# Attention values and row sums of a head in one whole-array product, values beside ones, in a ring of key tiles

**Profile.** The page is one execution under the profiler, slowest core; times in us unless marked ns, Lnnn a source line. Parts: engine busy times, 40 slices in busy tenths (PEclk is TensorE's granted clock), DMA queues, the critical chain, the costliest instruction groups (busy, mean ns, idle before and its releaser), DMA issues.

```text
span 2320.0 us, 46576 instructions; the slowest of 8 cores (2288.4 to 2320.0 us)
## 1 busy us (share of the span) xinstructions
PE 2152.9 (93%) x14257; PEld 985.1 (42%) x14257; DVE 1590.1 (69%) x2327; ACT 1375.6 (59%) x2002; POOL 673.2 (29%) x1023
## 2 busy tenths in 40 slices
PE   2479999999999999989999999999999998999997
PEld 1234433344444344445554555444444443444443
DVE  4687789897887545588777877456556564665664
ACT  4566687887588889947776676645555551011010
POOL 8221111113111015658777687600000000111111
PEclk9687899999999999999999999999999999999998
DMA  5441447864344314555445456675332557656553
GB/s 181 111 131 65 146 133 219 245 208 116 95 117 132 107 43 150 159 153 166 131 145 153 139 153 178 177 242 168 114 127 82 186 205 246 194 185 212 193 188 134
DMA packets 165535, 361.28 MB, mean 156 GB/s; under 512 B 21968, under 2 KB 78304, under 8 KB 162352
## 3 DMA queue, kind: packets, MB, share of 16 engines
q1 hardware_dynamic: 149808, 306.38, 42.0%
q0 software_dynamic: 14400, 47.72, 7.1%
q10 hardware_dynamic: 1088, 4.20, 0.5%
HBM read 237.66 MB, written 124.78 MB: 156 GB/s over the span
## 4 chain that ended last, share of the span: by engine, by line
PE 73%; DVE 9%; issue 7%; ACT 5%; DMA 4%; POOL 1%; DVEq 0%; ACTq 0%; SPq 0%; POOLq 0%
PE ps L1082 15%; PE ps L1076 15%; PE ps L830 8%; PE ps L994 8%; PE ps L885 7%; PE ps L1011 7%; PE ps L1021 5%; PE ps L854 2%; ACT arena L1151 2%; PE ps L869 1%; PE ps L814 1%; PE ps L963 1%; DVE arena L1595 1%; PE ps L932 1%; DMA arena<-hd 1%
## 5 line engine op out<-in xcount | busy, mean ns | idle before, releaser
L1151 ACT ACTIVATE arena<-ps 128x1024 bf16<-128x1024 f32 (+2 forms) x768 | 722.9, 977 | 176.3 <-PE ps L994 143.8
L1871 POOL TENSOR_SCALAR_AFFINE_SELECT arena<-arena 128x256 bf16<-128x256 bf16 x512 | 254.4, 508 | 732.9 <-ACT arena L1151 732.3
L1748 DVE SCALAR_TENSOR_TENSOR arena<-ps,arena 128x512 f32<-128x512 f32 x416 | 281.8, 690 | 197.8 <-ACT arena L1334 129.3
L1076 PE MATMUL ps<-arena 128*128 128x512 f16 x1792 | 394.5, 380 | 4.9 <-ACT arena L1347 3.3
L1082 PE MATMUL ps<-arena 128*128 128x512 f16 x1792 | 390.3, 381 | 6.3 <-DMA arena<-wpjd 4.6
L1011 PE MATMUL ps<-arena 128*64 128x512 bf16 (+2 forms) x1984 | 302.9, 339 | 25.2 <-DVE arena L1554 16.4
L994 PE MATMUL ps<-arena 64*128 64x512 bf16 (+2 forms) x1984 | 270.4, 331 | 28.3 <-ACT arena L1151 24.4
L1021 PE MATMUL ps<-arena 128*64 128x512 bf16 (+3 forms) x1664 | 292.9, 364 | 0.0
L1082 PEld LDWEIGHTS ps<-arena 128*128 128x128 f16 x1792 | 175.5, 98 | 220.7 <-issue 12.1
L1076 PEld LDWEIGHTS ps<-arena 128*128 128x128 f16 x1792 | 172.6, 98 | 226.6 <-issue 26.8
L885 PE MATMUL ps<-arena 128*128 128x512 bf16 x1024 | 257.9, 386 | 4.5 <-DVE arena L1632 4.5
(11 more groups left out here) (153 smaller groups left out, 2646.8 us busy)
## 6 DMA issues: line engine op xcount, KB each, us to landing
arena<-W_fc SPq DMA_DIRECT2D x64, 512.0 KB, 4.5
arena<-W_proj SPq DMA_DIRECT2D x64, 512.0 KB, 5.1
hd<-arena SPq DMA_DIRECT2D x64, 512.0 KB, 3.3
arena<-hd SPq DMA_DIRECT2D x16, 2048.0 KB, 8.5
arena<-x SPq DMA_DIRECT2D x32, 512.0 KB, 5.3
arena<-x POOLq DMA_DIRECT2D x32, 512.0 KB, 5.8
out<-arena POOLq DMA_DIRECT2D x31, 512.0 KB, 6.5
arena<-wfcd SPq DMA_DIRECT2D x16, 896.0 KB, 8.7
```

Of the source, the lines that this page charges most:

```text
L1076: i = t.matmul(out_bank, wfc[g][:, j, k, :], x_moving(sp, j, k), start=(j < 4 and k == 0), stop=(k == 3), skip_group_check=(j >= 4))
L1151: s_.activation(ptb[n % N_PT][:, :, q0:q1], ps[:, 1024 * j:1024 * (j + 1)].rearrange("p (h q) -> p h q", h=2)[:, :, q0:q1], AF.Exp, scale= ...
L1748: v.scalar_tensor_tensor(dst, product_bank, 1.0, a, ALU.bypass, ALU.add).then_inc(sem_, 1)
L1871: i = p.affine_select(out=ap, in_=ap, pattern=[[0, 2], [1, 128]], compare_op=ALU.is_ge, fill=0.0, base=0, channel_multiplier=-1)
```

**Timings so far.**

| | before |
|---|---|
| time, median of 3 runs | 2345.74 us (2323.22 to 2375.98) |
| profiled execution: time, span of its slowest core | 2321.55 us, 2320.0 us |
| spans and mean granted clock over the 8 cores | 2288.4 to 2320.0 us, 0.965 to 0.984 |
| busy PE, DVE, ACT, POOL | 93%, 69%, 59%, 29% |
| 100 to 400 us: PE, DVE, ACT busy, clock | 277.88, 236.50, 218.28 us, 0.85 |
| 400 to 700 us | 289.64, 254.37, 237.03 us, 0.99 |
| 700 to 1000 us | 294.55, 177.20, 261.79 us, 0.99 |
| 1000 to 1300 us | 278.92, 238.59, 199.31 us, 0.98 |
| 1300 to 1492 us | 178.21, 134.14, 142.06 us, 0.98 |

**Reference program.**

```python
xn = layernorm(x)                                   # x: 16 x 2048 x 1024
s = xn + global_attn(rmsnorm(xn))                   # 16 heads, 4 key/value heads of 64, causal
s = s + local_attn(rmsnorm(s))                      # the same heads, window of 256 keys
...
scores = q @ k.T / sqrt(64); scores[~mask] = -1e30
probs = softmax(scores); out = (probs @ v) @ wo     # per head
...
g = silu(ffn(xn))                                   # 1024 -> 4096 -> 1024, weights quantized to 8 bits
x = x + s * g
```

**Patch.** A key tile in SBUF now holds, for each pair of key/value heads, 64 columns of values, 64 of ones and 64 of values again. One product of 128 columns of weights then gives the values and the sums of a head at once: head 0 in bank 4 (values in rows 0 to 63, sums in 64 to 127), head 1 in bank 5 (sums, then values). The separate sums go. The reciprocal and the scaling at the end of a pair are each split by halves of the partitions: two Ln, one Exp, two multiplications. Two buffers of 16 key tiles become a ring of 21, with one new wait before tile 5 of a call; the ones are written while the ring is filled for the first time. All five order strings are new (here left out).

```diff
+N_VT = 21
...
-    vb = [take(4096, dims=(16, 2, 128))]
-    v_off = top[0]
-    vb.append(take(4096, dims=(16, 2, 128)))
+    v_off = x_off + 4096
+    v_ring = take(384 * N_VT, dims=(N_VT, 2, 192))
+    top[0] = x_off + 8192
...
+    def v_tile(call, kc):
+        return v_ring[:, (16 * call + kc) % N_VT]
+    def v_parts(call, kc):
+        block = v_tile(call, kc)
+        values = block.rearrange("p g (c x) -> p g c x", c=3)[:, :, 0:3:2, :]
+        return values, block[:, :, 64:128]
...
             for j, (kc, s0, s1, q0) in enumerate(parts):
+                block = v_tile(u // 4, kc)
                 for h in range(2):
-                    t.matmul(bank(4)[64 * h:64 * h + 64, q0:q0 + s1 - s0],
-                             vb[u // 4 % 2][:, kc, p // 4, 64 * h:64 * h + 64], ptb[n % N_PT][:, h, s0:s1],
-                             start=(first and j == 0), stop=(last and j == len(parts) - 1))
-
-            sums = [(s0, s1, q0) for _, s0, s1, q0 in parts]
-            if all(q0 == s0 for s0, s1, q0 in sums):
-                s0, s1 = width(n)
-                sums = [(s0, s1, s0)]
-            for j, (s0, s1, q0) in enumerate(sums):
-                for h in range(2):
-                    i = t.matmul(bank(5)[64 * h:64 * h + 64, q0:q0 + s1 - s0], ones_bf, ptb[n % N_PT][:, h, s0:s1],
-                                 start=(first and j == 0), stop=(last and j == len(sums) - 1))
+                    i = t.matmul(bank(4 + h)[:, q0:q0 + s1 - s0], block[:, p // 4, 64 * h:64 * h + 128],
+                                 ptb[n % N_PT][:, h, s0:s1],
+                                 start=(first and j == 0), stop=(last and j == len(parts) - 1))
             i.then_inc(pv_ps, 1)
...
-                seq.up(s_.activation(rec, bank(5), AF.Ln))
+                s_.activation(rec[0:64, :], bank(4)[64:128, :], AF.Ln)
+                seq.up(s_.activation(rec[64:128, :], bank(5)[0:64, :], AF.Ln))
...
-                v.tensor_tensor(attn_m[u % 2][:, pr, :], bank(4), rec, ALU.mult).then_inc(mul_set, 1)
+                for h in range(2):
+                    rows = slice(64 * h, 64 * h + 64)
+                    i = v.tensor_tensor(attn_m[u % 2][rows, pr, :], bank(4 + h)[rows, :], rec[rows, :], ALU.mult)
+                i.then_inc(mul_set, 1)
...
+                    if u >= 4 and c == N_VT - 16:
+                        v.wait_ge(pv_ps, N0[u - u % 4])
+                    dst, ones = v_parts(u // 4, c)
+                    if 16 * (u // 4) + c < N_VT:
+                        v.memset(ones, 1.0)
```

More of the change, by code:

```diff
@@ L392 @@
     "PE":
[L393 to L412, removed]
@@ L413 @@
-        "VSdSVVVSeSeSVVVSiSmVVVzzzi",
-    "ACT":
[L415 to L428, removed]
@@ L429 @@
-    "DVE":
[L430 to L440, removed]
@@ new lines @@
+        "zzzzzztShScSeVbSVbVdSSVSVVSSVVSzjShVcSeSfScVcSSSVVSSiSlSbVcVVmSdSjSkVVVtVaVbVVbVcVrSeSSfVbSSaVaVVSSeVSSf"
+        "SdVVbSSmSSaVVVSSVVVVaSSmShSSVVcSSVcVhSaSVVaSbVfScSrSScVaVaVSSVVVdSVjSdShSbSgSiVVaVVVVSSbVeShScVVaSSVfSSj"
+        "VSSVVVcSfSbSqSaVVVVVVVfSgSScVaVdVbSVbSSVVScVfSSkSSgVSVVaSSVaVVSaVSSVVVVaSbScSeSeVVSSdVVaVSSVbVVSSaVVSbSa"
+        "VaShSeSfSdSaVSaVaVaSSVVaVSSbVfSSVVVVSaSgSfSVdSVSVbVVSSVbVdSVSVbSaVSVcSdScSbSgSgVaVbVaVbSeSSVlSVSVVSaVaSb"
+        "VbVdSSbSaSsVVaVVVSaSSVVbSSfVaSaVSVaSaVaSdSjSaVaVaVaVaSSVaSVbVaSbSVVSbVVScSiSiSaSkVVeVcVVSfVaVSVaSaVSVaVS"
@@ new lines @@
+        "dSgSeSaVVSSbVVVSSVVaSVVaSSVaVaVeSSfSSbVaVVSbShSeSeSdVSSVVVVSSVVVVSSVaVSaVSSbVSaVaVcScShSaSdScVSSVVSVVSaV"
+        "VSSVVbVaVSSVaVVVaSaSlSaSaVVSVSVaSVSVaSaVSaVaSaVaSaVaVaSaVaSaVaSdVVaSaSeSdScSbSVVbSSVVVVaSSaVeSSaVeScVaVh"
+        "SSVSVaSVcSdSaVVSiSqSSVaVaVSSaVVaVbSSaVVSVVVSSaVaSVdSaVSVeSSgSiSSVVVVSSVVVVSSaVbVSVbSbVaSVSjSVSVeSeSgSgSS"
+        "VVaVeSSaVbVaSVSVaSVVVSSVaVVcScVVbSgSfSaVVVbSfSlSVVVaSfSeSeSaVaSfSfSeVVdShSjSaVaVVcSiSfVaVkSVhSdSkSbVaVVz"
+        "lVaVgVpVVbVxSaScSaVcSSaVaVaSdVSSbVbSSiVVSShSeSbVSSVaVVSSVaVVeSSjVSSaVVVcSSVhVVbSaSoSShSSaVVVVSSVaVVcSSlS"
@@ new lines @@
+        "ScVVaSSeVVVdSSVaVlSSmSSdVSbVlVSSVbVSaVbVcSbSoSSaVVVcVaSSdVVVbSSpVSSVVVSVVVcSSkSSbVVVSSaVVVaSSVVVaSSbVVcS"
+        "hSSgSbSbSVVVSSVaVSVbSSVVaSaVVSSaVfSSmSSaVVVVSSaVdVaSSaVbVbSVSbVSbVfSbSlSSVbVbSSVVVVSSVaVcSSVaVVaShSaSeSf"
+        "VVSSVVVVbSSaVVVSSaVbVgSSgShSSaVaVVSSVaVSbVSScVfSSaVcVhSbVViSSkSSVVbVSSVaVVSSVVVaVVcSdScSdSdVSVSVSVSVVVSS"
+        "VVVVaSSaSVVSSVaVScVSSaVbVaSShSSVVVVSSgSSjSSVVVVSeSlSVVSSVVVSaVbSSVVVVSSeSVVSSVVeSbVdSSmSSVVVVSShVVVSSVaV"
+        "fVSSfSaVaVSSiSVVVShSSlSdVSVVVSSaVbVaSbVbVaSSVbVeSdSVdSVaSSVcSVaVcShSbSeSbSVSbVaVaVSSVbVaSVSVaVSgSaVgSbSV"
@@ new lines @@
+        "VSaVaVScVjStSaVSVSVVcVbVVgSSlSfSbSdSaVaVcVSScVVdVlVVhSfSbSVhVSSbVbSVaSVSVSaVdSSdVaVeSaVeSaVbSaSaVbSSbVwV"
+        "VSbSaSeSdVcVbSbVeScVeVSSaVaVVVVSSaVoSVjSVSdVdVSbSkSfSVVVcSgSkSaVVSaVbSgSeSfVVSbVkSeSdSkSiSgVVaVeSvSaVVSV"
+        "cSnSdVaVVeSvVzaVVzzzzlVbVcVzoSjSfSbVaSVdSbVfSmSbVVSVnSlSfSVbVzdVeSnSeSbVaSVVbSkSmSaVVaSVeSfSxVSfVVdSzzVt"
+        "VhVdSrVhVVnSjSjSaVbSVdSfSaVfSkSiSVVVlSiSbVVVShSjSlSaVcVkVaSpSfSVVbSVlSqVzbSzzzdSVVbSoSgVbVaVyVVScVjSiSeS"
+        "aVVSVdSmSgSVVVSjSnSfShVaVzcVaSgSmSVVVbSgSkSVbVdSbVdSgShSdVrVhVyVbVzuShVbStVaVaVtShSjSVaSVdSaVdSeSkSVVVbS"
@@ new lines @@
+        "lSlVVbSbVbSeSfShVeStVVdSqSdSbVaSVaVbSkSjSgSeSzVaVaVzlVcVzmVzzVVSVpSgSeSVVaSVeSmSfSVVVdStSbVVSaVcSiSiVfVu"
+        "SgVfSfSfScVhSVaVfShSiSgVgVhVzzzdShScSrVVaVvVVSbVeSlSeSVVaSaVcSjSjSVVVbSkSmSVVVSeSgSfSgSVVVcSuSqSVbVSVfSw"
+        "VzdSvSzzpVVdSuVVVpViVVbScSaSaVfSaVaVSbScSVbVSVcSgSoSaVgSVVcSfSpSaVaVVSdSVVVbSbSVVVaSSpSVVVbShSiVVVzzzv",
+    "ACT":
+        "lmjlwlwmwmjlwaqaqklnqmqsklmmnqqtluksntqukqnutltuxExEmExExLXEEELXElEmmEalaqlqELEXEnEqEqExEmELEXEnxlmELqXq"
+        "EEnxmLXqxqLXEnLXElaEElEEaEEmEEELXEEnEEEELEXEEEEEElEEELnXEErEmEEEELlXEEEEEnELXEEmEEEEEEEELXEnrEELXEmrEEEr"
+        "EEELEEXalEEEmEEEaEELEXEEElEElEEnEEmEEELEXEEmEEEErEElEELEXEEEmEEnEElEEEEEELEXmElEEEEmEEEEnEELXlEEEEEEErEE"
+        "ELXElrEEmEEEEEEEnEELXEEmEEEELEXEEEEEEEEaraEElEEElEELEXEEEmEEnEEmEEEEEELEEXEEElEEEErEElEmELEXEnEEEEEEEEEE"
+        "mEElELEEXEEEEEEEErElmEEmEEEEEELXEEnEEElEEEErEEEEELEXEElEEmEEmEEEnEEEEELEXEEEEEEEEEEEELEXEEaLEXaEELEXEnEE"
+        "EErELEXErnELXEErELEXEnLXnELXrLXEEEaEEaEEEEELEXEEEnEEEELXEEEEEELEEXnEErEEEELEXEEEEEnEELXEErErEEEEELEXEnEE"
+        "EELXrEEErEELEXEaEEaEEEEEELEXEEEEEEEEnEEEEELEXErEEEEEEEEELXEEnEEEEEErEELEXEEEEEEEnEELEXEEEEEEEErEEEELXEEn"
+        "EEEEEELEXEEEEEEEEELXEEEEEErEEEEEEEErEEEELXEEErEEEEEEEEEEELXEEEEEEEEEEErEEELEXEEEEEEErEEEEEnEEELEXEEEEEQE"
+        "EEEQEECEEQECLnXCEEEQCEEQCECEEEEEQEQECCLnXEEECCEEEEEEQEECEECEEQEEQCLEXEnCEEECECEEQEECECEECELEXCEQELEXEEEL"
+        "EXEEQErECECELEXQnQELXECECELXErrELXCCQCCrQLnCECnXnQCCLQXECECEEELXEEELnEXECCQQECLEXECEnELEXECECELEXEQQECnL"
+        "CXCCQELXEnCCQLQXECEECEEELEXEQELXECnEQECLEXEQECCLEXEnEELXCEQCCCnCCEQELXEnQLCXECQELEXECECELEXEEEELEXnCCEQQ"
+        "CLEXEECLEXEnECELEXECQEQCLXCnCCQQELXCnELXCQEEEECELEXECELXEQECEnELEXECEQCLEXECEQEEnELECEXQCCCLXEQnCCCLnQXC"
+        "QELEXECECELEXEQELXEnECELEXCEQCCELEXEnEELECCXEQQELCnCXCCQEEQnELXCCQELEXECECELEXEQELEXEnECECELEXEQELEXCEEC"
+        "ELXnQCCEECQCQEnCCLXQnCLXECLEXEECELEXEQECELEXEQECCELEXECECLXEQELXEQELEXECECLEXELXCCCC",
@@ new lines @@
+    "DVE":
+        "lWWnxlnWnxWxnWxWWlalnbcadnlbcdalbcadbcdnnMlMnllnknaMbkcadlMtbunckdaMbtucMkdalbMcdtutuMlnnqqkaMObOcxdMqlq"
+        "ktausnxbMOcOlqdqktuMxansbOMcmOqdqkaxtuMsbcdOMOtulsmmMnlmmqlMqxmkanbncOdOMxqlmmqknaxMmutlbnslxcOdMmOqnqmk"
+        "xamutlxMbnscOmmOlxMqnwmqmkdaxtbsucMOdmOtummwsMmmllmmqwnqmxmkMawOnbmcwOxlMqlwndqmknaxMtwmmulbsmcwxnOdMmmO"
+        "lqmqnwkxatmuxwsMOlbnwOclxmwqMqkmdnamxmtubwscMdOOtwuswmMwmMqqkaMObOcqdqkaMstubOcMOdqqktauMsbOcOdqqkuaMbts"
+        "cMdOOutsMmmmqmqkaMOmbOcMqdqmktuasOMbOcmdqMqkatubscOdMOqmqkatumMsbOcdOtMummsmMmmqmqMkamObcdOqMqmmkatusMOO"
+        "mbcmqdqMkatmmubsOMcmOmqdqktuasMbcdOOtMu1sM1LOOOL2O2sMLLLOOLsMOLOTsqTqMTkasTbcqTdMqkatuMbXqcdqkaXMtbcuqdX"
+        "qkaMbtcduXtuMXqqMkaOMOOOMOsOMbsXMOOsMcqdqktuasXbqcqkdatqbqckdaMbucdtutuXMqqMkOabMcqdOXqkaMutObOMcXqdqMkt"
+        "aubOcOMqXdqktaMbucdOtuOMqXqkMaOMbOcdqqMkaXMtbuOOcMqdqktaXOuObqcqdkaMtbucdMtuOOXMqMqkOaOMqbXcqkdMuaOtMbcO"
+        "dqMXqktaMbOuOcqdXqktaMbucdOtuOMqMqXkMaOObMcqqdkaMuXtObOcqdMqktaXMuOObqcqdkautbcdMtuOOXMqMqkaMObcqMOqXdkt"
+        "uaMbOcOdqMqXktauObOcqdXqktaMbucdMtuOOMqXqMkaOMbcqMdqOkMuatXOMObcqdqktaXOuObqcqdkaMtbucMdOtuzXMOzzzMOMOXO"
+        "MOMMOMXMOOMOXOOOOOOOO",
@@ L443 @@
         "MMMMMMMMMMMMMMMMMMMMMMMMMMMMMMMMMMMMMMMMMMMMMMMMMMMMMMMMMMMMMMMMMMMMMMMMMMMMMQQQMMMQQQQQQQMMMQQQQQQMMMQQ"
-        "QQQMMMMMQMMMMQMMMQMMQMQMMMQQMMMMMQQMQWQMQMQMQMMMQQMMMQMMMQQMMQMMMMQMMMQQMQQMMQQMMQMQQMMMMMQMMMQMQMMQMMQQ"
-        "MMMMQMMQQMQQQMMMQMMMMMQMMQMMQMQMMQMMMQMMMMMQQMQQMQMQMMMMMQQMMMQMMQMQMMMMQMMMQMMQQQMQQQQMMMQMMMMMQMQMMQMM"
-        "MQQMMMMMMQMMQQMMQQQMQMQMQMQMMMMMMMQMMQMMMMQMMMQQQQMQQMQMMQMQMMMMQQMMMMMMQMMQMQQMMMMMMMMQMMQMMQMMMQ",
+        "QQMMMQMMQMMMMMMQMQQQMMMMMMQQMMMMQMMQMQQWMMQQMMMMQQMMQMQMMMMMMQQMQQMMMMQMQQQMMQQMMMMMQMQMMMQQMMMQMQMMQMMQ"
```

(15 more changed lines are left out.)

**Forecast.** TensorE was taken to bound attention; 25 us from switches and 7 to 10 us from starts, against 12 us charged for the handover, made about 22 us less. It predicted 2315 us, range 2285 to 2347 us.

**Outcome.** The kernel now needs 3.5% more time.

The changed kernel took 2418.09 us (median of 5 runs, 2396.31 to 2606.51), against 2345.74 us before. In some executions the cores of one die show a lower granted clock and a longer time, and the ratios leave these executions out. The ratio is 1.0346, with a 95% interval of 1.0307 to 1.0386: some 80 us more, where 22 us less were forecast. The profiled execution of the changed kernel spans 2394.8 us on its slowest core (2371.8 to 2394.8 us over the cores, clock 0.953 to 0.968); the one before spanned 2320.0 us.

A forecast was written before the change was run, and what follows sets the result against it.

The forecast's parts named there:

- The dropped products save no streaming: Attention's values and sums: 64-column pairs already run side by side, so whole-array products of 512 columns replace them at the same cost.
- 227 switches fewer at 0.11 us: TensorE in attention: tile-form switches fall from 1463 to 1236, which saves 25 us.
- 7 to 10 us of staggered starts: First products of 338 runs of values start 0.24 instead of 0.22 us apart; ending this saves 7 to 10 us.
- Most of the 165 us of longer handover hides; I charge 12 us: End of each of 128 pairs: second Ln and multiplication add 1.3 us, mostly hidden behind scores and other work; 12 us charged.
- Little of TensorE's idle time is a wait for another engine: Attention, 100 to 1492 us: TensorE is busy 1319 of 1392 us and seldom idles for another engine.
- at most 85% busy: VectorE and ScalarE get 88 and 77 us more work in stretches where they are at most 85% busy.
- The strongest way to the other side: A third of the handover's 165 us exposed and fuller VectorE delaying the pieces' banks would eat the gain, ending at 2365 us.
- its sum: The prediction's terms for attention added up to about 22 us less, with feed-forward unchanged.

**Why the prediction was wrong.**

The main cause of the measured 3.5% is the doubled handover at the end of each of the 128 pairs of heads: two logarithms and two multiplications, each over half the partitions, where there was one of each. In the kernel before, with nothing changed but the logarithm and the multiplication each split into two half-height instructions, the time rose by 5.3% (1.048 to 1.059), about 123 us. With the changed kernel's products and ring, but one instruction of each kind (which leaves normalization out) and the old orders, it was level with before (ratio 0.9964, 0.9927 to 1.0002).

Where the time went can be read from the distances from start to start of TensorE's products, less their columns at 2.4 GHz, from the start up to the feed-forward part. Distances under 0.3 us are mostly changes of form, or products at the lower level of the clock (1.2 GHz); longer ones are waits. One core of each kernel, us:

| kernel | short, at the higher clock | short, at the lower clock | long, before scores | long, before values | long, before other work |
|---|---|---|---|---|---|
| before (core 2) | 188.9 | 23.4 | 35.4 | 31.0 | 91.7 |
| before, logarithm split (core 3) | 180.7 | 24.3 | 88.2 | 35.5 | 94.5 |
| before, multiplication split (core 3) | 180.5 | 24.8 | 38.0 | 77.2 | 119.1 |
| before, both split (core 3) | 173.5 | 29.4 | 88.2 | 79.0 | 115.0 |
| whole-array products, ring, single handover, old orders (core 1) | 164.5 | 22.8 | 42.7 | 32.8 | 100.8 |
| changed kernel (core 6) | 163.7 | 36.4 | 82.8 | 53.1 | 105.5 |

From the first to the last row the sum rises by 71 us: the waits by 83, and the short distances fall by 12.

- **"The dropped products save no streaming": right.** The 64-column products already ran two at a time. After the change a step's columns take the same time (0.22 us per 512 columns), and TensorE's busy time is 2159.8 us against 2152.9, with 1664 products fewer. The Trainium skill, "TensorEngine Tiling (Array Packing)", Key Properties, says that different tiles can execute in parallel; the trace agrees, with 0.24 us for the 512 columns of two heads together.
- **"227 switches fewer at 0.11 us, and 7 to 10 us of staggered starts: about 33 us less": the mechanism was right, the size somewhat too large.** A gap between other work and values fell from 0.11 us to 0.02 or less. At the higher clock the short distances fell by 25 us in the changed kernel, and by 24 with its products in the old orders, so its 719 boundaries between values and other work, instead of 273, cost little (7.7 us of short distances in all, where the 273 had 25.9). The Trainium skill, "TensorEngine Tiling (Array Packing)", Key Properties, says that a change of tiling mode drains the engine; the trace agrees with 0.11 us at a change of form and 0.02 us or less without one. With the old orders and one instruction of each kind this gave 0.4% of time at the measured ratio, since the long distances grew by 18 us there (158 to 176).
- **"Most of the 165 us of longer handover hides; I charge 12 us": this step failed.** Its first half held: half the partitions cost what all do, 687 ns for the multiplication and about 590 ns for the logarithm. But with the second instructions taken out of the changed kernel, its profiled span fell from 2379 to 2305 us (medians of the cores): they cost about 74 us there, 0.57 of the 1.28 us per pair. With the order strings of before it was more: 0.96 us per pair in the kernel before, and 1.03 in the changed kernel (2424 against 2293 us). I had read the small wait of before (16.4 us in total, 10 times) as room. There was little: in 61 of 127 handovers of before the next values start less than 0.69 us after the multiplication has ended, with 0.25 us the least in any. With the multiplication alone split, the wait of the values rose from 16.4 us (10 times) to 53.4 us (59 times).
- **"Little of TensorE's idle time is a wait for another engine": this premise was a misreading.** From 100 to 1492 us it idled 73 us in the kernel before, and about 68 of them were waits for VectorE (34), ScalarE (29) and GpSimd (5). The two waits that later grew most were 41 of them.
- **The forecast didn't see one of the two ways by which the handover costs.** It counted the chain logarithm, reciprocal, multiplication, and took VectorE and ScalarE as at most 85% busy (ScalarE was busy 261.79 of the 300 us from 700 to 1000 us, 87%). But ScalarE works in a fixed line, and the second logarithm stands before exponentials that must empty a bank before the next scores can be written. With the logarithm alone split, the kernel took 2.1% more; scores waited 62.4 us for exponentials instead of 24.4, while the values' wait hardly moved (19.1 us).
- **The clock took a part that the forecast had at nothing.** The mean granted clock (median of the cores) fell from 0.979 to 0.966, and the short distances at the lower level grew by 13 us (23.4 to 36.4) in the changed kernel. With both instructions split in the kernel before, and no other change, it was 0.968; with a single handover 0.978 in the old orders and 0.974 in the new. So it goes with the added waiting, and a smaller part with the new orders; how is not shown.
- **The strongest way to the other side was named, and priced too low.** It had a third of the 165 us exposed, VectorE late with the banks of other work, and 2365 us; the kernel ended at 2418.09. The second part is seen too: with the multiplication alone split, long distances before other work grew by 27 us (91.7 to 119.1).
- **The new orders are not the loss; they soften it.** The changed kernel with the old orders was at 1.0555, with its own at 1.0346. They spread the values among other work (518 runs instead of 338): with a single handover the next values start 0.87 us after the multiplication (median), against 0.59 us with the old orders (the slowest core of each). The wait of the values for the multiplication is 35.7 us, against 58.6 us in the changed kernel with the old orders.
- **The forecast time doesn't follow from its sum.** 22 us off the median of 2345.74 us are 2324 us and not 2315; neither is near what was measured.

What is open: the ring of 21 tiles was not run apart from the form of the products; both together are within 0.7% of before. With a single handover the new orders cost some 12 us, or 0.5%, by one profiled execution of each (cores at 2300.4 to 2313.1 us against 2289.4 to 2295.5); no ratio with an interval confirms it.

**What to carry to other kernels.**

Where every engine has a hand-fitted order, a short wait in the profile can mean that the order fits, not that there is slack. Look how long after the handover the next engine starts, price an added instruction at up to its full time (here 0.57 to 1.03 us of 1.28 came out), and test it by adding only it to the old kernel. Look at what stands behind it in the line of its engine too, not only at its own chain. Here, merging products that already ran side by side in column tiles bought only the changes of form, some 25 us, and a layout that makes the evacuation two half-height instructions cost more than that.

**What the runs showed of the hardware.**

- An instruction over 64 partitions took as long as one over 128: 687 ns each for the 512-column multiplication, and 594 against 598 ns for the logarithm from PSUM. The Trainium skill, "VectorE: DVE Perf Modes", in its section on why `tensor_reduce` can't reduce along the partition axis, says that VectorE's datapath streams along the free dimension, with each lane a pipeline of its own; the multiplication's 687 ns agree.
- A change between tile forms cost 0.10 to 0.11 us (medians), on entry and on exit; whole-array products of different kinds followed each other with 0.02 us or less.
- The 0.59 and 0.69 us were exposed separately, by two different waits, and their costs nearly added up: 2.1% (0.9 to 3.3) and 2.7% (2.0 to 3.3) alone, 5.3% together.
- TensorE's mean granted clock was lower where it waited more: 0.966 in the changed kernel and 0.968 with both instructions split in the kernel before, against 0.979 in that kernel (medians of the cores).
